# Graph attention: two drains a period that raise TensorE's semaphores

**Profile.** One profiled execution on the slowest core, in us unless ns is written; L12 is line 12 of the kernel. 1 busy time (PEld: TensorE's weight loads), 2 busy tenths in 40 slices (PEclk: granted clock), 3 DMA queues, 4 the chain that ended last, 5 costly groups with the idle time before them and its releaser, 6 DMA issues.

```text
span 2714.7 us, 65777 instructions
## 1 busy us (share of the span) xinstructions
PE 2113.7 (78%) x18911; PEld 1554.7 (57%) x18912; DVE 1769.6 (65%) x6022; ACT 1300.4 (48%) x3789; POOL 1930.8 (71%) x2644
## 2 busy tenths in 40 slices
PE   1878888886788788687778888787777778788775
PEld 1766777774555555455555556555545555555455
DVE  7988888878555555555656556555555656665568
ACT  2444444436445444444445445444454445545443
POOL 2777777767767777777777777777777777777740
PEclk9999989967666765766767556666776666766677
DMA  3766666621212122212222222212212222212101
GB/s 89 242 212 214 212 207 211 210 70 34 44 33 44 36 44 44 43 37 44 42 38 44 44 36 44 44 36 44 44 36 44 44 36 43 44 36 44 35 16 25
DMA packets 175637, 196.23 MB, mean 72 GB/s; under 512 B 95203, under 2 KB 97939, under 8 KB 173265
## 3 DMA queue, kind: packets, MB, share of 16 engines
q1 hardware_dynamic: 125078, 138.90, 18.4%
q0 software_dynamic: 50048, 51.35, 11.0%
HBM read 184.87 MB, written 5.25 MB: 70 GB/s over the span
## 4 chain that ended last, share of the span: by engine, by line
POOL 41%; PE 21%; issue 19%; DVE 9%; DMA 7%; POOLq 1%; DVEq 1%; ACT 1%; ACTq 0%; SPq 0%
POOL XS L528 38%; DMA XS<-x_dram,dst_bs 7%; PE psM L1369 3%; PE psN L1245 3%; PE psV L1369 2%; PE psM L1245 2%; PE psS L1410 2%; PE psV L1236 2%; PE psX L1236 1%; DVE O L817 1%; PE psN L1359 1%; POOL Pm L465 1%; PE psT L1364 1%; PE psX L1359 1%; PE psA L1230 1%
## 5 line engine op out<-in xcount | busy, mean ns | idle before, releaser
L528 POOL DMA_INDIRECT XS<-x_dram,dst_bs x1564 | 1495.0, 956 | 486.1 <-issue 447.7
L814 DVE SCALAR_TENSOR_TENSOR l_st<-l_st,alpha,rsum 64x1 f32 x782 | 169.3, 216 | 558.4 <-PE psM L1369 276.4
L1410 PE MATMUL psS<-XT,Ubuf 96*128 96x512 f32 x522 | 420.3, 901 | 15.4 <-ACT Ubuf L1095 15.3
L1369 PEld LDWEIGHTS psV<-XS,PT 128*128 128x128 f32 x1568 | 287.9, 274 | 1.6 <-ACT PT L1144 1.3
L1369 PE MATMUL psV<-XS,PT 128*128 128x64 f32 x1568 | 286.8, 348 | 0.7 <-ACT PT L1144 0.7
L1369 PEld LDWEIGHTS psM<-XS,dst_bs 128*128 128x128 f32 x1560 | 285.7, 273 | 1.6 <-ACT dst_bs L1144 1.6
L1369 PE MATMUL psM<-XS,dst_bs 128*128 128x64 f32 x1560 | 285.0, 348 | 0.7 <-ACT dst_bs L1144 0.7
L886 DVE TENSOR_REDUCE rmax<-psS 128x1 f32<-128x512 f32 x391 | 270.2, 691 | 20.3 <-PE psS L1410 5.3
L1359 PEld LDWEIGHTS psN<-ident,XS 128*128 128x128 f32 x390 | 57.9, 185 | 392.8 <-issue 392.1
L1144 ACT COPY PT<-psT 128x512 f32<-128x512 f32 x196 | 114.8, 586 | 349.3 <-PE psT L1364 348.7
L1359 PEld LDWEIGHTS psX<-ident,XS 128*128 128x128 f32 x392 | 58.7, 185 | 385.8 <-issue 384.6
(11 more groups left out here) (280 smaller groups left out, 4321.6 us busy)
## 6 DMA issues: line engine op xcount, KB each, us to landing
big<-in_edge_attr_2x SPq DMA_DIRECT2D x195, 512.0 KB, 4.2
big<-dst_turned SPq DMA_DIRECT2D x49, 512.0 KB
XS<-x_dram,dst_bs POOLq DMA_INDIRECT x1564, 2.5
O<-codes_dram SPq DMA_DIRECT2D x200, 6.0 KB
x_dram<-x SPq DMA_DIRECT2D x12, 128.0 KB, 1.9
out<-big SPq DMA_DIRECT2D x12, 128.0 KB
codes_dram<-O SPq DMA_DIRECT2D x3, 384.0 KB
big<-in_src SPq DMA_DIRECT2D x1, 768.0 KB
```

Source lines behind the costliest of these rows:

```text
L528: pool.indirect_dma_start(xs(k, j), None, x1_dram, bass.IndirectOffsetOnAxis(ap=idx2[b % SB][:, k * CPP + j:k * CPP + j + 1], axis=0)).the ...
L814: dve.scalar_tensor_tensor(out=ls, in0=ls, scalar=al[half], in1=rs[half], op0=ALU.mult, op1=ALU.add)
L1369: last = pe.matmul(ps, pt[:, j * P:(j + 1) * P], xs(k, j), start=(j == 0), stop=(j == CPP - 1))
L1410: pe.matmul(psSc[1 - a][:, :], Ubuf[1 - a][:, :], XT[(J - 1) % 3][:, :], start=True, stop=True).then_inc(s_done, 1)
```

**Old kernel.**

| | before |
|---|---|
| median of 3 runs | 2713.0 us (2711.27 to 2717.5) |
| profiled execution, its own time | 2716.64 us |
| span of the profile | 2714.7 us |
| PE busy | 2113.7 us (78%) |
| POOL busy | 1930.8 us (71%) |
| DVE busy | 1769.6 us (65%) |
| ACT busy | 1300.4 us (48%) |
| mean granted clock of TensorE | 0.729 |

**Computes.**

```python
x = _layernorm(x + _L0_gnn_ref(x, edge_attr3_2x64, src, dst), axis=-1)
...
Q = jnp.einsum('nf,hfd->hnd', x, Wq)
K = jnp.einsum('nf,hfd->hnd', x, Wk)
V = jnp.einsum('nf,hfd->hnd', x, Wv)
s = jnp.einsum('hef,hef->eh', Q[:, receiver], K[:, sender]) * scale
m = jax.ops.segment_max(s, receiver, num_segments=n)
p = jnp.exp(s - m[receiver])
denom = jax.ops.segment_sum(p, receiver, num_segments=n)
alpha = p / denom[receiver]
msg = alpha.T[:, :, None] * V[:, sender]
agg = jax.vmap(lambda mh: jax.ops.segment_sum(mh, receiver, num_segments=n))(msg)
out = jnp.nan_to_num(agg.mean(axis=0))
return x + out @ Wout
```

**Modification.** The four semaphores of PE's period become two. `first_half` is raised by a drain of PE that stands behind the rows and the weighing; `second_half` by a drain behind the probabilities and the scores. The waits of ACT and DVE go over to these two: ACT's copy of the rows and DVE's update wait for `first_half`, ACT's copy of the probabilities and DVE's maximum wait for `second_half`. The further visits of a chunk, which stood between the probabilities and the scores on PE, now stand behind the second drain. The matmuls, their sizes and the order of the four parts stay.

```diff
@@ in the DVE part: the initial values, and the waits of one period
-            for s, n in ((s_done, 2), (nm_kept, 3), (pv_done, 4), (nm_taken, 2), (cur_done, 2), (tp_done, 2), (exp_done, 3), (pt_done, 4),
+            for s, n in ((second_half, 1), (nm_kept, 3), (nm_taken, 2), (cur_done, 2), (exp_done, 3), (pt_done, 4),
...
-                    dve.wait_ge(s_done, vv)
+                    dve.wait_ge(second_half, m if isinstance(m, int) else dve.snap(vv - 1, min_val=H2))
                     dve.tensor_reduce(rmax[:, q:q + 1], psSc[q][:, :], AX_X, ALU.max)
                 if on(4):
-                    dve.wait_ge(pv_done, vv)
+                    dve.wait_ge(first_half, vv)
@@ in the ACT part: the waits of one period
                 if on(0):
-                    act.wait_ge(tx_done, vv)
+                    act.wait_ge(first_half, vv)
                     take_rows(XT[J % 3], a)
                     take_U(Ubuf[a], cols, u_done)
                 if on(2):
-                    act.wait_ge(tp_done, vv)
+                    act.wait_ge(second_half, m + 2 if isinstance(m, int) else act.snap(vv + 1, min_val=H2 + 2))
                     act.copy(PTs[a][:, :], psT[:, :]).then_inc(pt_done, 1)
@@ in the PE part: turn_rows, turn_probs and weigh return their last matmul
-                last.then_inc(tx_done, 1)
+                return last
...
@@ in the PE part: one period
                     turn_rows(J % S2, a)
                 if on(4):
                     pe.wait_ge(pt_done, vv)
-                    weigh((J - 4) % S2, PTs[a], psVc[a][:, 0:D], pv_done)
+                    weigh((J - 4) % S2, PTs[a], psVc[a][:, 0:D])
+                pe.drain().then_inc(first_half, 1)
                 if on(3):
                     pe.wait_ge(exp_done, vv)
-                    turn_probs(Pms[1 - a], psT, tp_done)
-                    further_visits(J - 3)
+                    turn_probs(Pms[1 - a], psT)
                 if on(1):
                     pe.wait_ge(mask_done, vv)
                     pe.wait_ge(u_done, vv)
-                    pe.matmul(psSc[1 - a][:, :], Ubuf[1 - a][:, :], XT[(J - 1) % 3][:, :], start=True, stop=True).then_inc(s_done, 1)
+                    pe.matmul(psSc[1 - a][:, :], Ubuf[1 - a][:, :], XT[(J - 1) % 3][:, :], start=True, stop=True)
+                if on(3) or on(1):
+                    pe.drain().then_inc(second_half, 1)
+                if on(3):
+                    further_visits(J - 3)
```

More of the change, by code:

```diff
@@ L235, in gnn_resnorm_kernel @@
         xg = [sem(f"x1_gathered{k}") for k in range(S2)]
-        (tx_done, s_done, mask_done, u_done, tp_done, pt_done, pv_done, upd,
+        (first_half, second_half, mask_done, u_done, pt_done, upd,
          cur_done, exp_done, al_done, nm_kept, nm_taken) = (
-            sem(n) for n in ("tx_done", "s_done", "mask_done", "u_done", "tp_done", "pt_done",
-                             "pv_done", "upd", "cur_done", "exp_done", "al_done", "nm_kept", "nm_taken"))
+            sem(n) for n in ("turned_and_weighed", "probs_turned_and_scored", "mask_done", "u_done", "pt_done",
+                             "upd", "cur_done", "exp_done", "al_done", "nm_kept", "nm_taken"))
         (x_mask, x_u, x_s, x_max, x_nm, x_cur, x_kept, x_exp, x_tp, x_pt, x_pv, x_upd) = (
@@ L1359, in turn_rows, with turn_probs, weigh @@
                     last = pe.transpose(psXc[b][:, j * P:(j + 1) * P], two, ident[:, :])
-                last.then_inc(tx_done, 1)
-            def turn_probs(probs, ps, done):
+                return last
+            def turn_probs(probs, ps):
                 for j in range(CPP):
                     last = pe.transpose(ps[:, j * P:(j + 1) * P], probs[:, j * P:(j + 1) * P], ident[:, :])
-                last.then_inc(done, 1)
-            def weigh(k, pt, ps, done):
+                return last
+            def weigh(k, pt, ps):
                 for j in range(CPP):
                     last = pe.matmul(ps, pt[:, j * P:(j + 1) * P], xs(k, j), start=(j == 0), stop=(j == CPP - 1))
-                last.then_inc(done, 1)
+                return last
             def further_visits(J):
@@ L1381, in further_visits @@
                         pe.sem_inc(turn_steps, 1)
-                        turn_probs(PmX, psA, x_tp)
+                        turn_probs(PmX, psA).then_inc(x_tp, 1)
                         pe.wait_ge(x_pt, xx)
-                        weigh(J % S2, PTX, psA[:, 0:D], x_pv)
+                        weigh(J % S2, PTX, psA[:, 0:D]).then_inc(x_pv, 1)
                         pe.reg_add(xv, xv, 1)
```

**Effect.** New time over old: 1.181, so slower.

| | before | after |
|---|---|---|
| median, 8 runs each | 2713.03 us (2709.83 to 2718.16) | 3205.54 us (3199.29 to 3208.23) |
| span of the profile | 2714.7 us | 3207.1 us |
| POOL busy | 1930.8 us | 1919.7 us |
| PE busy | 2113.7 us | 2589.1 us |
| mean granted clock of TensorE | 0.729 | 0.588 |

The change makes the kernel 1.181 times as long (95% interval 1.180 to 1.182), 492 us more. Nearly all of it lies in the attention: the first rows are turned at 659 us in both, the last ones 486 us later than before.

The account below looks back on a forecast made before the run. The prediction took PE's loop (4.58 + 0.58 + 0.25 + 0.4, 5.8 us at the lower clock) to pass POOL's 5.07; with a sixth at full clock, 5.33 us a period, about 100 us more plus a little: 2825 us, range 2715 to 2990.

Parts of the forecast that it names:

- the late signals: Copy of the probabilities to PT waits for the scores, and the next weighing needs it: 0.58 us in PE's loop.
- the lost overlap: On PE, weights and matmuls no longer run ahead of the one before across a drain: some 0.4 us a period.
- The bound: In the attention, POOL's gathers set the pace before, 5.07 us a period; PE's loop goes above it at the lower clock.
- The period at the lower clock: PE's loop in the attention after the change: 5.8 us at clock 0.50, against 3.8 us at the full clock.
- hand-overs: Handing over twice around the copy of the probabilities to PT: about 0.25 us in PE's loop.
- The share of full clock: PE in the attention: full clock falls from a third to a sixth of the time, 5.33 us a period, about 100 us more.
- my own figure for none: Attention with no full clock at all: 5.8 us a period, 391 x 0.73 = 285 us more.
- What the slots can even out: XS's eight slots nearly even out PE's varying pace; POOL running out behind further visits costs only a little more.
- The strongest way to the other side: PE falls behind, catches up in stretches of full clock, and POOL never misses a slot: not slower, 2715 us.

**Why the prediction was wrong.**

**The main cause.** The two drains, not the late signals, cost 439 of the 492 us: with both taken out and the signals left as late as in the change, the kernel took 2766.5 us. A drain holds PE's sequencer until the array is empty (2.67 us at the median behind the scores). Then what the sequencer does before the next matmul is idle time of the array: 0.08 us behind the weighing, where matmuls used to overlap by 0.21 us; 0.64 us behind the scores, where the branch of the further visits now stands, and 1.37 us in every fourth period, where the load of the visits comes on top. With branch, load and visits moved out of that place and both drains kept, the kernel took 3048.3 us, 157 us less. The prediction priced the drains by the lost overlap alone, 0.4 us a period; it had no term for the sequencer's work behind them.

**The bound.** That POOL's gathers set the pace before, at 5.07 us a period, and PE stood just behind, was right; measured between the first and the last rows a period was 5.04 us. That PE's loop would go over it was right too. After the change POOL waits 600 us for slots.

**The period at the lower clock.** I put it at 5.8 us: PE's three parts, 4.58 us, the copy of the turned probabilities, 0.58, its hand-overs, 0.25, and 0.4 for the drains. 5.80 was measured in the periods without a load. That the sum was right is luck; its parts were not. The copy isn't in the loop: with an early signal for the probabilities beside both drains the period stayed at 5.79 us and the time at 3197 us. Against the 4.58 us from one weighing to the next that PE took before when it was catching up (below), the drains cost 5.80 - 4.58 = 1.22 us instead of 0.4, and that filled the copy's place. Without drains the copy is in the loop, and its hand-overs took 0.09 us there, not 0.25 (0.04 from the end of the scores to the copy, 0.05 from the copy to the weights). Counted from the starts of PE's parts at the lower clock, in a stretch before where PE was catching up (4.58 us from the weighing of one chunk at 1616.53 to that of the next at 1621.11) and in the period at 1702.97, it adds up:

```profile
1616.53 1.81 PE L1369 MATMUL psV<-XS,PT 128*128 128x64 f32 x8
...
1618.13 1.06 PE L1364 MATMUL psT<-ident,dst_bs 128*128 128x128 f32 x4
...
1618.98 1.91 PE L1410 MATMUL psS<-XT,Ubuf 96*128 96x512 f32 x2
...
1620.69 0.64 PE L1359 MATMUL psN<-ident,XS 128*128 128x128 f32 x2
1621.11 1.81 PE L1369 MATMUL psM<-XS,dst_bs 128*128 128x64 f32 x8
```

From weighing to probabilities 1.60 us before and 1.89 after, to the scores 0.85 and 0.91, to the next rows 1.71 and 2.55, to the next weighing 0.42 and 0.45: 4.58 and 5.80. Before, the probabilities began 0.21 us before the weighing was through and the rows 0.20 us before the scores were; behind a drain neither can. The Trainium skill (TensorE: Matmul & The Clock Gate, "Step-by-step: what each phase is for") says that weight loads are pulled ahead of matmuls in flight. The trace agrees: before, the probabilities' weight load began at 1506.15, 0.42 us before the weighing ended (1504.76 + 1.81 = 1506.57), and behind the drain there is none ahead.

```profile
1504.76 1.81 PE L1369 MATMUL psV<-XS,PT 128*128 128x64 f32 x8
...
1506.15 0.87 PEld L1364 LDWEIGHTS psT<-ident,dst_bs 128*128 128x128 f32 x4
```

**The load.** The prediction had no term for the load of the numbers of visits in every fourth period. It makes the mean period 5.99 us instead of 5.80, 0.19 x 391 = 74 us.

**The share of full clock.** This is the step that failed by most. I put it at a sixth, and so 5.33 us a period and 100 us; measured was none, 0.50 in the whole attention. With my own figure for none, 285 us more, the prediction would have said about 3000 us, outside the range that I gave. As an estimate, of the 380 us by which the likeliest time was too low, this term is 185 (285 less 100), the load 74 and the further visits 94 (106, see below, less the 12 that I left for them). The reason that I gave, a PE less densely busy, fits the change as far as it goes: at the lower clock PE was busy 9.44 of 10 us in a stretch before and 8.3 in the mean after (1577 of 1900 us). The clock was 0.66 before, 0.65 without drains, 0.60 with the drain behind the weighing alone, 0.54 with the one behind the scores alone and 0.50 with both. But busy time doesn't settle it. With both drains and the sequencer's work moved away PE was busy 9.0 of 10 us (1716 of 1900), with shorter gaps, and the clock stayed at 0.50. With the drain behind the scores alone it rose to 0.67 right behind 10 us in which PE was busy 8.60:

```profile
1380.00:1390.00 10.00, 8.60 (x29) 5.51 (x29) 4.97 (x20) 4.92 (x16) 6.82 (x8) 0.50 0.11 25
1390.00:1400.00 10.00, 8.08 (x33) 4.86 (x33) 5.66 (x22) 4.41 (x14) 6.92 (x8) 0.67 0.38 81
```

The Trainium skill (same page, "What's actually happening") has the lower clock as the state at rest and activity as what releases it. Measured as busy time these kernels don't line up in that order, and the measurement decides. What it is about two drains that keeps the full clock away stays open.

**What the slots can even out.** I had the further visits of a chunk cost a little. PE falls back by about 10 us at each of the 11 (rows at 1827.89, a visit, rows at 1855.50 after the change: 27.6 us for three periods of 5.99, 9.6 us too many). A visit by itself was nearly as long before (rows to rows, the period with one took 12.5 to 14.2 us, and 14.1 to 14.7 after the change). But before, the stretches of full clock and the slack to the gathers took that up, and the mean period stayed at 5.04 us. After, PE is the bound and has no faster clock to catch up with, so it is paid in full. Of the 485 us that the attention grew, 0.95 x 390 = 370 us are longer ordinary periods; the other 115 us are in the main the visits, 11 x 9.6 = 106 us.

**The strongest way to the other side.** I said that the change might cost nothing if PE fell behind and caught up in stretches of full clock. The kernel without drains comes near that (2766 us); with both drains there were no such stretches.

**What stays open.** How the 439 us divide between the gaps and the lost clock wasn't tried, since nothing here sets the clock by itself. An estimate from rows: at the lower clock the loop was 5.21 us without drains and 5.99 with them, 0.78 x 391 = 305 us; the other 134 us would be the clock and the visits no longer made up for.

**What to carry to other kernels.**

A drain costs more than the time to empty the array: the branch and the register load that followed it here moved from behind the matmuls to in front of the next one, and moving them away gave back 157 us. Before merging semaphores behind a drain, ask what the sequencer does next, and let the last matmul raise the semaphore where the order of completion allows it. Where PE is just below the bound at the lower clock, drains can also take away the stretches of full clock with which it made up its delays (here part of them with one drain a period, all with two), so price the change with the full clock gone altogether, and take that for the end of the range at the least.

**What the runs showed of the hardware that was not expected.**

- The branch on PE's sequencer takes 218 ns at the median (67 to 465). The Trainium skill (Advanced Engine Details and Errata, "Control Flow Timing") gives 108 ns for a compare-and-branch; the measurement decides here.
- The load of four registers from SBUF takes 332 ns on the sequencer, but behind a drain the gap with it was 0.73 us longer (1.37 against 0.64): the branch took 0.36 us there instead of 0.22, the counter's addition 0.12 instead of 0.07, and a register operation stood behind the load.
- Behind the drain after the weighing, with nothing but waits to do, the matmuls were idle for 0.08 us and the weight loads for 0.26; behind the one after the scores, with the branch moved away, the matmuls for 0.35 us.
- Two drains together cost 89 us more than the sum of what each cost alone, and the granted clock went 0.65, 0.60, 0.54, 0.50 with none, the cheap one, the dear one and both.
- Busy time doesn't order the granted clock. With both drains and the sequencer's work moved away, PE was busy 9.0 of 10 us in the mean and the clock stayed at 0.50; with the drain behind the scores alone, it rose to 0.67 behind 10 us with 8.60 busy.
